# A transformer block's last stage: its first units moved into the attention's last unit, its last two units finished singly

**Profile.** The page is one execution under the profiler, slowest core; times in us unless marked ns, Lnnn a source line. Parts: engine busy times, 40 slices in busy tenths (PEclk is TensorE's granted clock), DMA queues, the critical chain, the costliest instruction groups (busy, mean ns, idle before and its releaser), DMA issues.

```text
span 846.9 us, 17720 instructions
## 1 busy us (share of the span) xinstructions
PE 757.9 (89%) x6105; PEld 544.9 (64%) x6105; DVE 664.8 (78%) x1558; ACT 625.2 (74%) x1246; POOL 323.1 (38%) x384
## 2 busy tenths in 40 slices
PE   4999978888988899995679999999999999988993
PEld 3999966633344444344457888877778888765762
DVE  6799886987777777776667889888888888873574
ACT  2777757977667776764367888898989888874765
POOL 5375870000000000003612455555555555554766
PEclk9999998999999999996779999999999999996997
DMA  9000000000000000001000000000000000000112
GB/s 332 5 2 1 1 1 1 0 1 0 1 1 1 0 1 1 1 0 57 1 2 2 2 2 1 0 0 0 0 0 0 0 0 0 2 2 1 39 65 98
DMA packets 5960, 13.16 MB, mean 16 GB/s; under 512 B 913, under 2 KB 2194, under 8 KB 5650
## 3 DMA queue, kind: packets, MB, share of 16 engines
q1 hardware_dynamic: 5906, 12.47, 4.1%
HBM read 8.28 MB, written 4.19 MB: 15 GB/s over the span
## 4 chain that ended last, share of the span: by engine, by line
PE 40%; POOL 4%; DVE 3%; ACT 3%; issue 2%; POOLq 0%; ACTq 0%; DVEq 0%
PE ps L1725 7%; PE ps L1736 7%; PE ps L1749 4%; PE ps L1660 3%; PE ps L1719 3%; PE ps L1673 3%; PE ps L1882 2%; PE ps L1698 2%; PE ps L1667 2%; PE ps L1691 2%; PE ps L1703 2%; PE ps L1700 2%; PE ps L1872 2%; ACT y L1387 1%; POOL rs L1217 1%
## 5 line engine op out<-in xcount | busy, mean ns | idle before, releaser
L872 PE MATMUL ps<-room,W 128*128 128x512 f16 (+2 forms) x546 | 119.8, 370 | 10.4 <-ACT go_l L918 10.4
L1299 ACT ACTIVATE prob<-ps,negmax 128x256 f32<-128x256 f32 x256 | 100.6, 485 | 4.6 <-DVE negmax L1451 3.8
L1127 POOL MEMSET V<- 128x16 f16 x4 | 0.4, 204 | 264.2 <-issue 264.2
L872 PEld LDWEIGHTS ps<-room,W 128*128 128x128 f16 x546 | 52.6, 98 | 72.5 <-ACT go_l L918 15.6
L918 ACT ACTIVATE l_room<-ps,bias,gate_unscale 128x512 f32<-128x512 f32 (+2 forms) x82 | 62.1, 758 | 38.2 <-PE ps L872 37.9
L1451 DVE TENSOR_REDUCE negmax<-ps 128x4 f32<-128x1024 f32 x64 | 78.3, 1223 | 12.1 <-PE ps L1725 11.5
L1459 DVE TENSOR_TENSOR probT<-ps,probT 128x512 f16<-128x512 f32 x128 | 82.2, 683 | 5.8 <-ACT probT L1308 5.4
L1308 ACT ACTIVATE probT<-ps 128x512 f16<-128x512 f32 x128 | 69.3, 595 | 10.8 <-PE ps L1736 10.7
L872 PE MATMUL ps<-hhi_l,W 128*128 128x512 f16 (+2 forms) x256 | 68.7, 370 | 8.5 <-DVE hhi_l L977 8.5
L1736 PE MATMUL ps<-ident,prob 128*128 128x128 f32 x512 | 69.2, 279 | 6.2 <-ACT prob L1299 4.2
L968 DVE SCALAR_TENSOR_TENSOR go_l<-go_l,gg_l 128x512 f32<-128x512 f32 (+2 forms) x66 | 44.5, 674 | 27.2 <-ACT gg_l L927 26.6
(11 more groups left out here) (222 smaller groups left out, 2120.4 us busy)
## 6 DMA issues: line engine op xcount, KB each, us to landing
X<-in_x SPq DMA_DIRECT2D x8, 512.0 KB, 8.8
out<-res SPq DMA_DIRECT2D x16, 256.0 KB, 2.0
room<-in_Wih SPq DMA_DIRECT2D x1, 1024.0 KB, 12.5
room<-in_Whh SPq DMA_DIRECT2D x1, 1024.0 KB, 12.7
l_room<-in_rows SPq DMA_DIRECT2D x1, 576.0 KB, 3.3
adjT<-in_adjT SPq DMA_DIRECT2D x1, 256.0 KB, 2.7
adj_sb<-in_adj SPq DMA_DIRECT2D x1, 256.0 KB, 4.4
l_room<-in_W SPq DMA_DIRECT2D x2, 128.0 KB, 3.4
```

What stands on the lines that cost most here:

```text
L872: return nc.tensor.matmul(ps[:, 4 * L + g, 0:N], W[:, w, g * P:(g + 1) * P], v, start=start, stop=stop)
L1299: last = nc.scalar.activation(prob[:, s % 2, h, :], scores(s)[:, h, :], ACT.Exp, bias=negmax[:, s % 2, h:h + 1])
```

**Old kernel.**

- median of 3 runs: 848.15 us (847.9 to 850.12)
- the profiled execution: 848.74 us, span 846.9 us
- PE (TensorE) busy: 757.9 us, 89%
- DVE (VectorE) busy: 664.8 us, 78%
- ACT (ScalarE) busy: 625.2 us, 74%
- POOL (GpSimd) busy: 323.1 us, 38%

**Computes.**

```python
h = relu(layernorm(x)); x = x + gnn0(h, adj)       # two graph convolutions, four windowed LSTMs
h = relu(layernorm(x)); x = x + gnn1(h, adj)
# gnn1, for x of [32, 256, 128]:
x1 = relu(layernorm((L_norm @ x) @ Wc + bc) * g1 + be1) + x
o  = softmax(where(adj > 0, q @ k.T / sqrt(32), -1e9)) @ v        # 4 heads, q, k, v = x1 @ Wq, Wk, Wv
x2 = layernorm(x1 + o @ Wo + bo) * g2 + be2
m  = gelu(x2 @ W1 + b1) @ W2 + b2                                  # 128 -> 256 -> 128
return layernorm(x2 + m) * g3 + be3
```

**Patch.** The hidden products of units 0 and 1 stand inside the attention's last unit, and their GELUs between ScalarE's last pieces of the attention. The output products of units 0 and 1 and the hidden product of unit 2 are placed among unit 15's last turn and projection. The sum and moments of unit 15's attention follow the statistics of unit 0 on VectorE, and the turn of its x2 follows unit 6's output product. Units 14 and 15 form statistics groups of their own. Unit 15 is scaled by g3 on VectorE and stored in two halves. The three functions `last_x2`, `hidden` and `mlp_out` are moved ahead of `body` unchanged (left out here).

```diff
--- before.py
+++ after.py
@@ -1077,6 +1077,25 @@
             stored = [count(f"stored{s}", 16) for s in range(2)]
             PAIRS = UNITS // 2
+            GROUPS = PAIRS + 1
+            LAST_X2 = 6
+            last_z = sem("last_z")
+            last_g = sem("last_g")
+            last_res = sem("last_res")
+            last_stored = sem("last_stored")
+            def group_of(unit):
+                return unit // 2 if unit < UNITS - 2 else unit - UNITS + 1 + PAIRS
+            def column_of(unit):
+                return unit % 2 * UT if unit < UNITS - 2 else 0
+            def columns(g):
+                return 2 * UT if g < PAIRS - 1 else UT
+            def last_unit(g):
+                return 2 * g + 1 if g < PAIRS - 1 else g + UNITS - 1 - PAIRS
             h_turned = count("h_turned")
             copied = count("copied")
             x_added = count("x_added")
@@ -1111,12 +1130,18 @@
                         sp.dma_start(W, d[n]).then_inc(l1_loaded, 16)
                     for s in range(2):
                         stored[s].start(sp)
-                    for unit in range(UNITS):
+                    for unit in range(UNITS - 1):
                         sp.wait_ge(res_made.sem, res_made.done(unit))
                         sp.dma_start(out[:, unit * UT:(unit + 1) * UT, :],
                                      res[:, unit % 2, :, :]).then_inc(stored[unit % 2].sem, 16)
+                    for half in range(2):
+                        tiles = slice(2 * half, 2 * half + 2)
+                        sp.wait_ge(last_res, half + 1)
+                        sp.dma_start(out[:, (UNITS - 1) * UT + 2 * half:(UNITS - 1) * UT + 2 * half + 2, :],
+                                     res[:, 1, tiles, :]).then_inc(last_stored, 16)
                     for s in range(2):
-                        sp.wait_ge(stored[s].sem, stored[s].done(UNITS // 2 - 1))
+                        sp.wait_ge(stored[s].sem, stored[s].done(UNITS // 2 - 1 - s))
+                    sp.wait_ge(last_stored, 32)
                 @block.gpsimd
                 def _(pool):
@@ -1207,17 +1232,17 @@
                     make_late_sums(UNITS - 2)
                     def mlp_rstd(g):
-                        b = g % 2
+                        b, n = g % 2, columns(g)
                         pool.wait_ge(st3.sem, st3.done(g))
                         if g > 1:
-                            pool.wait_ge(z3_made.sem, z3_made.done(2 * g - 3))
-                        nc.gpsimd.tensor_tensor(ve3[:, b, :], mo3[:, b, VAR, :], eps[:, 0:2 * UT],
+                            pool.wait_ge(z3_made.sem, z3_made.done(last_unit(g - 2)))
+                        nc.gpsimd.tensor_tensor(ve3[:, b, 0:n], mo3[:, b, VAR, 0:n], eps[:, 0:n],
                                                 ALU.add).then_inc(rs3_made.sem, 1)
                         pool.wait_ge(rs3_made.sem, rs3_made.done(g, 1))
-                        nc.gpsimd.tensor_tensor(rs3[:, b, :], ve3[:, b, :], minus_half[:, 0:2 * UT],
+                        nc.gpsimd.tensor_tensor(rs3[:, b, 0:n], ve3[:, b, 0:n], minus_half[:, 0:n],
                                                 ALU.pow).then_inc(rs3_made.sem, 1)
                         pool.wait_ge(rs3_made.sem, rs3_made.done(g, 2))
-                        nc.gpsimd.tensor_tensor(nm3[:, b, :], mo3[:, b, NMEAN, :], rs3[:, b, :],
+                        nc.gpsimd.tensor_tensor(nm3[:, b, 0:n], mo3[:, b, NMEAN, 0:n], rs3[:, b, 0:n],
                                                 ALU.mult).then_inc(rs3_made.sem, 1)
                     def mlp_scale(unit):
@@ -1234,8 +1259,8 @@
                             mlp_scale(2 * g - 1)
                         else:
                             make_late_sums(UNITS - 1)
+                    mlp_rstd(GROUPS - 1)
                     mlp_scale(UNITS - 2)
-                    mlp_scale(UNITS - 1)
                 @block.scalar
                 def _(act):
@@ -1364,12 +1389,6 @@
                     copy_h(13)
                     copy_h(14)
                     walk(act, body)
-                    exps(UNITS - 1, 3)
-                    turn_p(UNITS - 1, 2)
-                    normalise(1, UNITS - 2, y2, z2)
-                    turn_p(UNITS - 1, 3)
-                    turn_x2(UNITS - 2)
-                    turn_o(UNITS - 1)
                     def gelu(unit, s):
                         act.wait_ge(m_mm.sem, m_mm.done(unit - 2))
@@ -1379,27 +1398,39 @@
                                                  bias=cols[:, 1 + j:2 + j]).then_inc(gelu_made.sem, 1)
                     def mlp_normalise(unit):
-                        b = unit // 2 % 2
-                        act.wait_ge(rs3_made.sem, rs3_made.done(unit // 2))
+                        b = group_of(unit) % 2
+                        act.wait_ge(rs3_made.sem, rs3_made.done(group_of(unit)))
                         for k in range(UT):
-                            n = unit % 2 * UT + k
+                            n = column_of(unit) + k
                             y = y3[:, unit % Y_SLOTS, k, :]
                             last = nc.scalar.activation(y, y, ACT.Identity, bias=nm3[:, b, n:n + 1],
                                                         scale=rs3[:, b, n:n + 1])
                         last.then_inc(z3_made.sem, 1)
-                    for g in range(PAIRS):
+                    exps(UNITS - 1, 3)
+                    turn_p(UNITS - 1, 2)
+                    gelu(0, 0)
+                    normalise(1, UNITS - 2, y2, z2)
+                    turn_p(UNITS - 1, 3)
+                    gelu(1, 1)
+                    turn_x2(UNITS - 2)
+                    turn_o(UNITS - 1)
+                    for g in range(1, PAIRS):
                         gelu(2 * g, 0)
                         gelu(2 * g + 1, 1)
-                        if g == 0:
+                        if g == 1:
                             normalise(1, UNITS - 1, y2, z2)
-                        else:
-                            if g == 1:
-                                turn_x2(UNITS - 1)
-                            mlp_normalise(2 * g - 2)
-                            mlp_normalise(2 * g - 1)
+                        if g == LAST_X2 // 2:
+                            turn_x2(UNITS - 1)
+                        mlp_normalise(2 * g - 2)
+                        mlp_normalise(2 * g - 1)
                     mlp_normalise(UNITS - 2)
-                    mlp_normalise(UNITS - 1)
+                    act.wait_ge(rs3_made.sem, rs3_made.done(GROUPS - 1))
+                    for k in range(UT):
+                        y = y3[:, (UNITS - 1) % Y_SLOTS, k, :]
+                        nc.scalar.activation(y, y, ACT.Identity, bias=nm3[:, (GROUPS - 1) % 2, k:k + 1],
+                                             scale=rs3[:, (GROUPS - 1) % 2, k:k + 1]).then_inc(last_z, 1)
                 @block.vector
                 def _(dve):
@@ -1591,8 +1622,6 @@
                     turn_p(UNITS - 1, 3)
                     make_o(UNITS - 1, 2)
                     make_o(UNITS - 1, 3)
-                    add_o(UNITS - 1, 1)
-                    moments_y2(UNITS - 1)
                     def result(unit):
                         dve.wait_ge(zg3_made.sem, zg3_made.done(unit))
@@ -1610,27 +1639,44 @@
                                                 X2[:, unit * UT:(unit + 1) * UT, :], ALU.add).then_inc(y3_out.sem, 1)
                     def stats_m(unit):
-                        g, half = divmod(unit, 2)
+                        g, n = group_of(unit), columns(group_of(unit))
                         dve.wait_ge(y3_out.sem, y3_out.done(unit))
                         for k in range(UT):
-                            last = nc.vector.bn_stats(bn3[:, g % 2, half * UT + k, :], y3[:, unit % Y_SLOTS, k, :])
-                        if half == 1:
+                            last = nc.vector.bn_stats(bn3[:, g % 2, column_of(unit) + k, :],
+                                                      y3[:, unit % Y_SLOTS, k, :])
+                        if unit == last_unit(g):
                             last.then_inc(st3.sem, 1)
                             dve.wait_ge(st3.sem, st3.done(g, 1))
                             dve.wait_ge(rs3_made.sem, rs3_made.done(g - 2))
-                            moments_of(dve, bn3[:, g % 2, :, :], mo3[:, g % 2, :, :], st3, g, 1)
+                            moments_of(dve, bn3[:, g % 2, 0:n, :], mo3[:, g % 2, :, 0:n], st3, g, 1)
                     for g in range(PAIRS):
                         add_m(2 * g)
-                        if g > 1:
+                        if 1 < g < PAIRS - 1:
                             result(2 * g - 4)
                         stats_m(2 * g)
+                        if g == 0:
+                            add_o(UNITS - 1, 1)
+                            moments_y2(UNITS - 1)
+                        if g == PAIRS - 1:
+                            result(2 * g - 4)
                         add_m(2 * g + 1)
```

(57 more changed lines are left out.)

**Outcome.** New time over old: 1.0068, so slower.

The change made the kernel slower: 855.33 us (853.06 to 856.02, 6 runs) beside 849.4 us, a ratio of 1.0068 (95% interval 1.0051 to 1.0085). 1.0041 of 849.4 is 3.5 us, 1.0068 is 5.8 us.

The account below looks back on a forecast made before the run. ScalarE's order of normalisations before GELU 4, not TensorE, was taken to release unit 4; 3.3 - 3 + 0.5 gave about 1 us gained, predicting 846.7 us, range 843.4 to 850.0.

Parts of the forecast that it names:

- The chain ahead of unit 4: Start of last stage: ScalarE's order, not TensorE, releases unit 4, 15.5 us after the projection; TensorE idles 7 us.
- When that chain starts: Unit 15's output projection: moves from 771.16 to about 772.7 us, behind three products of some 1.75 us.
- the strongest scenario against it: Gap near 763: if the clock falls there too, projection and all behind come 3 us later; kernel takes 851 us.
- the 3.3: Unit 4's output product: starts near 788.3 instead of about 791.7, leaving some 3.3 us of the 9 gained.
- The fall of the clock: New idle stretch ahead of unit 4: clock falls, and 6 us at half speed take back about 3 us.
- The end: After the last output product: between a gain of 1 us and a loss of 0.5; 0.5 gained in the sum.
- the second set of moments: End of the kernel: VectorE gets a second set of moments and a store ahead; no size of its own.
- the chain of stores: End: unit 15's result waits for unit 13's store, which waits for unit 11's; no size of its own.

**Why the prediction was wrong.**

It forecast 846.7 us, 1.4 us gained on the 848.15 us that the first three runs of the kernel before gave, within 843.4 to 850.0. The kernel takes 855.33 us beside 849.4, a ratio of 1.0068, and 1.0041 in a second set of runs. It gave slower by over 0.3% a chance of 0.12.

The main cause: the work moved forward ran into a chain at either end of the last stage that the move did not shorten. At the start, ScalarE normalises unit 15 and units 0 and 1 before GELU 4, so TensorE stands idle for 7.08 us and then runs at half clock. At the end, the last result waits for a store to free its buffer. The two losses are about equal. With the start of the stage changed alone (units 0 to 2 moved forward, statistics, normalisations and stores at the end as before) the kernel took 852.19 us beside 849.66, with the end changed alone (units 14 and 15 in groups of their own, unit 15 scaled on VectorE and stored in halves) 851.19. Counted from the attention's last row maximum, these traces are 2.3 and 2.2 us longer than before, that of the whole change 4.5 in one profile and 4.6 in another.

The forecast's sum had three terms, and the trace shows each:

| | forecast | measured |
|---|---|---|
| unit 4's output product comes earlier by | 3.3 us | 1.4 us |
| the lower clock takes back | 3 us | 2.8 us |
| the end gains | 0.5 us | -3.0 us |

**The chain ahead of unit 4: right.** Units 2 and 3 were to reach TensorE about 9 us earlier; their output products came 8.5 us earlier. It was said that ScalarE, which must normalise unit 15 and then units 0 and 1 before GELU 4, holds unit 4's output product 15.5 us behind the projection, and that TensorE then idles 7 us. It measured 15.8 and 7.08 us. With the GELUs of units 4 and 5 put ahead of the normalisations of units 0 and 1 the gap at unit 4 was gone, so the order is what held it; a gap of 6.14 us came ahead of unit 6. Behind the row maximum that kernel took 92.8 us, where the start alone took 94.9 and the kernel before 92.6. Its median was only 1.0 us lower (851.20 instead of 852.19).

**When that chain starts: 1.2 us too early.** The projection was expected to end 18.4 us after the row maximum (772.7 on the old profile); it ended after 19.6, where before it was 16.8. The cause is the first output product, 3.34 us on the chain of waits at half clock, behind a wait of 2.67 us. It was expected at 1.75 us. The forecast named this as the strongest scenario against it, a projection 3 us later; it came at less than half that size. Another 0.5 us of the 3.3 was never there: the forecast put unit 4's old start at 791.7, and the trace of the kernel before has it at 791.18. With 0.3 us more on the chain itself, unit 4's output product came 1.4 us earlier than before, not 3.3.

**The fall of the clock: right.** After the 7.08 us gap the granted clock was 0.50, and two groups of products took 3.78 and 2.80 us instead of 2.05 and 1.72: 2.8 us, where 3 were forecast. Unit 4 starts 1.4 us ahead of the old schedule, unit 5's output product 1.4 us behind it, and the last output product ends 1.5 us behind. The Trainium skill, "TensorE: Matmul & The Clock Gate", section "Part 1: The HAM clock gate (the "warmup" mystery)", says that activity releases the throttle and idling brings it back, between 1.2 and 2.4 GHz; the trace agrees, with 1.00 where the gap begins and 0.50 behind it.

**Unit 15's x2: overlooked, and small.** Its turn now stands behind unit 8's hidden product on TensorE, while ScalarE waits for it ahead of the normalisations of units 4 and 5; a gap of 1.42 us follows ahead of unit 8. With the copy put behind the normalisations the gap was 0.89 us and the kernel 851.86 us, no difference that the runs can tell.

**The end: the step that failed in sign.** It was put between a gain of 1 us and a loss of 0.5. With the end changed alone, the stretch from the last output product to the end of the span grew from 13.8 to 16.0 us, and with the whole change to 16.8. The savings came: from the end of unit 15's moments to the end of its normalisation 4.0 us instead of 6.2. Two costs outweigh them. VectorE is done with unit 15's moments later, 6.7 us behind the last output product instead of 2.7, since it does a second set of moments and a result ahead of them, partly held up by GpSimd. That makes the stores of units 11 and 13 late as well, and the last result waits for them. The forecast named both, the second set of moments and the chain of stores, but gave neither a price of its own; the chain of stores starts only when VectorE gets to the result of unit 11, at 843.98. With a result buffer of its own for unit 15 the stretch from its normalisation to its last half shrank from 3.9 to 1.8 us, the whole end from 16.8 to 14.2 us, and the kernel took 851.96 us (1.0025): the wait for unit 13's store costs 2.1 us, and with it goes most of what the end loses.

**A part that the forecast lacks: 0.9 us at the end from the start alone.** With the start alone changed, the stretch behind the last output product grew from 13.8 to 14.7 us, though no instruction of the end was changed: the first step of the last moments took 1.05 us instead of 0.19, beside a GpSimd scaling; in the kernel before such a scaling was over by 835.14, just after that step began.

**The range.** Two gains of 3.3 and 0.5 us and a loss of 3 were balanced to 0.8 us; the 846.7 us stands 1.4 below the kernel before, 0.6 more than this sum. Both gains, the start of the chain and the end, were set near their favourable bounds.

What stays open is the size in time, between about 3.5 and 5.8 us, of which 4.5 are located. The profile of the changed kernel reaches the row maximum 2.7 us later than that of the kernel before, in code that the change does not touch. These 2.7 us are there within the first 27 us of the execution, where the same products take nearly twice as long in one profile (timeline; first the kernel before, then the changed one):

```profile
18.71 1.89 PE L268 MATMUL ps<-room 128*128 128x256 f32 x8
...
23.45 1.14 PE L756 MATMUL ps<-l_room,room 128*128 128x128 f32 x8
```

```profile
19.35 3.62 PE L268 MATMUL ps<-room 128*128 128x256 f32 x8
...
26.11 1.14 PE L756 MATMUL ps<-l_room,room 128*128 128x128 f32 x8
```

From there on the distance stays. In the other profiles the row maximum starts between 753.42 and 757.04 us, and executions of one and the same kernel are as far apart: the kernel before took 847.8 to 851.4 us, the changed one 852.8 to 856.1. So this part looks like a difference between executions and not like a cost of the change, but no run was made to show it. Nor was the second set of moments tried without the rest of the end, so its share of the 3.0 us is read from the traces alone.

**What to carry to other kernels.**

Moving work into a hole only helps as far as the next instruction that waits for something else: before crediting it, follow each in-order engine to the first instruction whose input does not come earlier, here the GELU that stood behind normalisations fed by the last unit. Putting it ahead of them brought back 2.1 of the 2.3 us that the start had cost behind the row maximum. If a hole of several microseconds opens there, price the clock too. At the end of a kernel, count the reuse of store buffers as part of the chain: two buffers and a store of 2.1 us mean that finishing faster ends in a wait, and a third buffer for the last result took that wait away, though with it the whole change was still slower than the kernel before (1.0025).

**What the runs showed of the hardware.**

VectorE operations with both inputs in SBUF were held up by the GpSimd operation beside them, small ones for nearly its whole length. At the end of the changed kernel the first step of unit 15's moments (128x4) took 1.12 us, from 842.34 to 843.46, while GpSimd's scaling ran from 842.17 to 843.43; before, the same step on 128x8 took 0.19 us. The result at 839.00 took 1.79 us instead of 0.69, beside a scaling from 838.98 to 840.24. In the run with a buffer of its own it fell the other way: GpSimd's scaling took 1.82 us instead of 1.26. The Trainium skill, "SBUF — State Buffer", section "SBUF: two separate sides", says that the two engines share a port pair as an exclusive lock, which the one that starts first holds for the whole instruction; the trace agrees, with those numbers.

A store of 256 KB from issue to landing took 2.1 us, and one of 128 KB 1.7 us (medians of the changed kernel's last 29 us): halving the last store saves 0.4 us of its latency, not half of it.
